# Two MLP openings moved into the last batch of the attention ahead of them, tokens loaded earlier, one square root per batch

## The diff under test

- The tokens of batch 0 of each MLP are loaded, normed and turned in the last batch of the attention ahead: in REAR of `attention0` between the third output and the projections, through banks 2 and 3; in `attention1` in the last group's 20 steps (statistics at step 4, root at 7, apply at 8, turns at 10, 12, 14, 16). The first matmul of the MLP then waits for the attention's last bank (`O3`) instead.
- Raw tokens of later batches go to three new buffers in RA (`raws`), up to two batches ahead; the applied halves still go to `nt`. SP's order of loads changes with it: in REAR four halves behind the first residual; before the last group of `attention1` two halves, two more after its last projection; the accumulators (`onto`) behind `stored`.
- Statistics and root are made once a batch (4 tiles) instead of twice (2 tiles each): one table load for the root and one back to Gelu. Group 0 is written out, batch by batch, instead of a loop.
- In `attention0` the norm of the next batch is split: statistics before the values, apply before the third query projection; the root on ACT follows `p_hi_(b, 0)`, with an exponential of one column behind it; the context is split before the third maxima instead of after. POOL's low parts of the output weights go behind the second probabilities of batch 0.

```diff
...
+        yT_, g_, *ahead_ = cut(RA, [2 * KT * B * S, 2 * 4 * S] + 3 * [HALF * D])
+        yT = yT_.rearrange("p (b h k n) -> p b h k n", b=B, h=2, k=KT)
...
+        raws = [nt, gf] + [ahead_[(q - 1) % 3] for q in range(2, 2 * B)]
+        halves = [nt, gf] + (2 * B - 2) * [nt]
...
+            def tokens_ahead(L, q):
+                sp.dma_start(raws[q], tokens((x1, x2)[L.index])[:, q // 2, (q % 2) * HALF:(q % 2 + 1) * HALF, :])\
+                    .then_inc(nt_loaded[q % 4], 16)
...
+                        if kind == REAR and t == 0:
+                            wait_apart(sp, (w0_qo, 2 * KT + ONE))
+                            for q in range(4):
+                                tokens_ahead(LAYERS[0], q)
...
+                        if last and c == G - 1:
+                            wait_apart(sp, (pb_full, at(0, b, USES, use1(f"R{G - 1}", last) + 1)),
+                                       (parted[0][1], at(0, b, 32, 32)), (parted[1][1], at(0, b, 32, 32)))
+                            for q in range(2):
+                                tokens_ahead(LAYERS[1], q)
...
+                    for q in (2, 3):
+                        sp.wait_ge(pb_full, at(0, B - 1, USES, use1("O3", True) + 1))
+                        tokens_ahead(L, q)
                     sp.wait_ge(stored1, 16 * TT * B + ONE)
...
-                for q in range(2 * B):
-                    if q > 1:
-                        sp.wait_ge(t_full, 4 * B * L.index + 2 * q + ONE)
-                    sp.dma_start(gf if q == 1 else nt,
-                                 mid[:, q // 2, (q % 2) * HALF:(q % 2 + 1) * HALF, :]).then_inc(nt_loaded[q % 2], 16)
-                    for b in {2: (0, 1), 3: (2, 3)}.get(q, ()):
-                        sp.dma_start(acc_[:, b * TT * D:(b + 1) * TT * D].rearrange("p (t d) -> p t d", d=D),
-                                     left[:, b, :, :]).then_inc(acc_loaded, 16)
+                dst = tokens((xm, out)[L.index])
+                def onto(b):
+                    sp.dma_start(acc_[:, b * TT * D:(b + 1) * TT * D].rearrange("p (t d) -> p t d", d=D),
+                                 left[:, b, :, :]).then_inc(acc_loaded, 16)
+                onto(0)
+                onto(1)
+                for q in range(4, 2 * B):
+                    if q > 4:
+                        sp.wait_ge(normed, applied(L, q - 3) + ONE)
+                    tokens_ahead(L, q)
+                    if q == 5:
+                        onto(2)
+                        onto(3)
...
+                        if kind == FRONT and c == 1:
+                            weights_lo(1)
...
-                weights_lo(1)
...
+                    if ahead:
+                        sqrt(b + 1)
+                        act.activation(cols[:, NPAR + 3:NPAR + 4], cols[:, NPAR:NPAR + 1], ACT.Exp)
                     values(b, kind)
                     q_hi(b, "Q3", kind, b)
-                    if ahead:
-                        sqrt(b + 1)
                     p_hi_(b, 1)
+                    if ahead:
+                        context(b, kind)
...
+                    else:
+                        sqrt_mlp(LAYERS[0], 0)
...
+                    else:
+                        turned_mlp(LAYERS[0], 0, 0, 2)
+                        turned_mlp(LAYERS[0], 0, 1, 3)
                     p_hi_(b, 3)
                     o_hi_(b, 2)
...
                         o_hi_(b, 3)
+                        turned_mlp(LAYERS[0], 0, 2, 2)
+                        turned_mlp(LAYERS[0], 0, 3, 3)
...
+                            if last and c == G - 1:
+                                if i == OPEN_NORM + 3:
+                                    sqrt_mlp(LAYERS[1], 0)
+                                if i in OPEN_TURN:
+                                    turned_mlp(LAYERS[1], 0, OPEN_TURN.index(i), 2 + OPEN_TURN.index(i) % 2)
...
                     if ahead:
-                        sqrt(b + 1, 0)
+                        sqrt_mlp(L, b + 1)
                     gelu(1)
-                    if ahead:
-                        turned(b + 1, 0)
                     gelu(2)
                     if ahead:
-                        turned(b + 1, 1)
-                        sqrt(b + 1, 1)
+                        turned_mlp(L, b + 1, 0)
+                        turned_mlp(L, b + 1, 1)
                     gelu(3)
                     if ahead:
-                        turned(b + 1, 2)
-                        turned(b + 1, 3)
...
+            def norm_stats(L, nb):
+                before = applied(L, 2 * nb - 1) if nb else 4 * B * L.index
+                for h in range(2):
+                    q = 2 * nb + h
+                    dve.wait_ge(nt_loaded[q % 4], 16 * (2 * L.index + q // 4 + 1) + ONE)
+                    for t in range(HALF):
+                        op = dve.bn_stats(stats[:, HALF * h + t, :], raws[q][:, t, :])
+                op.then_inc(normed, 1)
+                wait_apart(dve, (normed, before + 1 + ONE))
+                for t in range(TT):
+                    op = dve.bn_aggr(mv[:, t, :], stats[:, t, :])
+                if L.index == 0:
+                    op.then_inc(var_ready, 1)
+                else:
+                    op.then_inc(normed, 1)
+                    dve.wait_ge(normed, before + 2 + ONE)
+                    dve.tensor_tensor(sdev[:, :], mv[:, :, 0], mv[:, :, 0], ALU.mult).then_inc(normed, 1)
+                    dve.wait_ge(normed, before + 3 + ONE)
+                    dve.tensor_tensor(mv[:, :, 1], mv[:, :, 1], sdev[:, :], ALU.add).then_inc(var_ready, 1)
+            def norm_inverse(L, nb):
+                wait_apart(dve, (sd_ready, at(base(L, 1), nb, 1, 1)))
+                dve.reciprocal(rstd[:, :], sdev[:, :]).then_inc(normed, 1)
+            def norm_apply(L, q):
+                wait_apart(dve, (normed, applied(L, q - q % 2) - 1 + ONE))
+                if q > 2:
+                    wait_apart(dve, (t_full, at(base(L, 4), 0, 4, 2 * q)))
+                for t in range(HALF):
+                    i = HALF * (q % 2) + t
+                    dst, src = halves[q][:, t, :], raws[q][:, t, :]
+                    if L.index == 0:
+                        op = dve.tensor_scalar(dst, src, mv[:, i, 0:1], rstd[:, i:i + 1], ALU.subtract, ALU.mult)
+                    else:
+                        op = dve.tensor_scalar(dst, src, rstd[:, i:i + 1], None, ALU.mult)
+                op.then_inc(normed, 1)
...
+                    if ahead:
+                        norm0_stats(b + 1)
                     values(b, kind)
                     if behind:
                         projected(b, 0, "pO0", kind, 1)
+                    if ahead:
+                        norm0_apply(b + 1)
                     q_lo(b, "Q3", kind)
-                    if ahead:
-                        norm0(b + 1)
                     p_lo_(b, 1)
+                    if ahead:
+                        context(b + 1, "nC", kind)
                     less_max(b, 2)
-                    if ahead:
-                        context(b + 1, "nC", kind)
                     inv_sum(b, 2)
                     if behind:
...
+                    else:
+                        norm_stats(LAYERS[0], 0)
...
+                    if not ahead:
+                        norm_inverse(LAYERS[0], 0)
+                        norm_apply(LAYERS[0], 0)
+                        norm_apply(LAYERS[0], 1)
+                        turned_mlp(LAYERS[0], 0, 0, 2)
+                        turned_mlp(LAYERS[0], 0, 1, 3)
...
+                            if last and c == G - 1:
+                                if i == OPEN_NORM:
+                                    norm_stats(LAYERS[1], 0)
+                                if i == OPEN_NORM + 4:
+                                    norm_inverse(LAYERS[1], 0)
+                                    norm_apply(LAYERS[1], 0)
+                                    norm_apply(LAYERS[1], 1)
+                                if i - 1 in OPEN_TURN:
+                                    turned_mlp(LAYERS[1], 0, OPEN_TURN.index(i - 1), 2 + OPEN_TURN.index(i - 1) % 2)
...
+                    if ahead:
+                        norm_stats(L, b + 1)
                     gelu(0)
                     if ahead:
-                        norm(b + 1, 0)
+                        norm_inverse(L, b + 1)
+                        norm_apply(L, 2 * b + 2)
                     gelu(1)
-                    if ahead:
-                        turned(b + 1, 0)
                     gelu(2)
                     if ahead:
-                        turned(b + 1, 1)
-                        norm(b + 1, 1)
+                        turned_mlp(L, b + 1, 0)
+                        norm_apply(L, 2 * b + 3)
+                        turned_mlp(L, b + 1, 1)
                     gelu(3)
                     if ahead:
-                        turned(b + 1, 2)
-                        turned(b + 1, 3)
+                        turned_mlp(L, b + 1, 2)
+                        turned_mlp(L, b + 1, 3)
...
```

(39 more changed lines are left out.)

152 lines of the change are left out of this document (59 added, 93 removed).

## What the kernel has to compute

```python
# layer 0: queries from x, keys and values from ctx
x = layer_norm(hidden, ln1_w, ln1_b)
q, k, v = x @ q_w + q_b, ctx @ k_w + k_b, ctx @ v_w + v_b      # split in 16 heads
out = softmax(mask(q k^T * scale)) v
hidden = out @ cproj_w + cproj_b + hidden
y = gelu(layer_norm(hidden, ln2_w, ln2_b) @ fc_w + fc_b) @ proj_w + proj_b
xm = hidden + y
# layer 1: queries from xm; keys and values from [ctx, xm]
att = softmax(mask(q k^T / 32)) v
att = att @ out_w + out_b + xm
out = gelu(rmsnorm(att, postnorm_w) @ mlp_w1 + mlp_b1) @ mlp_w2 + mlp_b2 + xm
```

## Where the time went without the edit

| | us |
|---|---|
| median of 3 runs | 1924.19 |
| lowest, highest | 1913.62, 1928.75 |
| profiled execution | 1917.38 |
| its span in the trace | 1915.6 |
| PE busy | 1655.5 |
| DVE, ACT, POOL busy | 1000.4, 724.8, 540.7 |

### One profiled run, no edit

The page is one execution under the profiler, slowest core; times in us unless marked ns, Lnnn a source line. Parts: engine busy times, 40 slices in busy tenths (PEclk is TensorE's granted clock), DMA queues, the critical chain, the costliest instruction groups (busy, mean ns, idle before and its releaser), DMA issues.

```text
span 1915.6 us, 23461 instructions
## 1 busy us (share of the span) xinstructions
PE 1655.5 (86%) x6993; PEld 1239.4 (65%) x6993; DVE 1000.4 (52%) x1628; ACT 724.8 (38%) x1280; POOL 540.7 (28%) x543
## 2 busy tenths in 40 slices
PE   5787895689999998888988898988886489999998
PEld 4676774567778786555665565656542367787887
DVE  4565563464333335577766756775774355433333
ACT  3433331452111111367556646763675153111111
POOL 2232146202231314233323423351365400404000
PEclk9797798799999998798988999999976699999999
DMA  5011014400010124323223223222220420101001
GB/s 171 1 39 61 22 47 135 143 33 26 19 36 9 54 102 136 99 82 117 60 77 88 81 70 95 92 81 70 71 81 11 149 77 22 44 0 44 0 28 59
DMA packets 60722, 126.03 MB, mean 66 GB/s; under 512 B 10397, under 2 KB 10722, under 8 KB 60642
## 3 DMA queue, kind: packets, MB, share of 16 engines
q1 hardware_dynamic: 53602, 102.08, 16.6%
q0 software_dynamic: 7040, 23.07, 4.0%
HBM read 90.25 MB, written 34.60 MB: 65 GB/s over the span
## 4 chain that ended last, share of the span: by engine, by line
PE 68%; DVE 13%; issue 7%; ACT 5%; DMA 4%; POOL 2%; SPq 1%; DVEq 0%; ACTq 0%; POOLq 0%
PE bank L1965 17%; PE bank L1977 17%; PE bank L1830 5%; PE bank L1865 3%; DVE RA L1362 3%; PE bank L1826 3%; PE bank L1880 3%; DVE FA L1397 3%; PE bank L1921 3%; PE bank L1881 3%; PE bank L1843 2%; PE bank L1636 2%; PE bank L1660 2%; DMA FA<-after_att 2%; PE bank L1711 2%
## 5 line engine op out<-in xcount | busy, mean ns | idle before, releaser
L1965 PE MATMUL bank<-RA,W 128*128 (+1 forms) x1536 | 379.3, 399 | 9.7 <-DVE RA L1362 8.9
L1977 PE MATMUL bank<-W,RA 128*128 128x512 f32 x1536 | 383.1, 401 | 4.7 <-DVE RA L1362 4.3
L1965 PEld LDWEIGHTS bank<-RA,W 128*128 128x128 f32 x1536 | 290.3, 190 | 83.1 <-issue 13.1
L1977 PEld LDWEIGHTS bank<-W,RA 128*128 128x128 f32 x1536 | 289.4, 190 | 78.3 <-DVE RA L1362 9.9
L805 POOL TENSOR_TENSOR RA<-FA,RA 128x512 fp32r<-128x512 f32 (+1 forms) x160 | 216.9, 1359 | 422.2 <-ACT FA L1038 421.9
L1362 DVE TENSOR_TENSOR RA<-FA,RA 128x512 fp32r<-128x512 f32 (+2 forms) x308 | 266.1, 865 | 73.3 <-ACT FA L1038 59.7
L1111 ACT ACTIVATE FA<-bank,cols 128x512 f32<-128x512 f32 x128 | 88.2, 689 | 513.7 <-PE bank L1965 513.5
L1037 ACT ACTIVATE RA<-bank 128x512 fp32r<-128x512 f32 (+1 forms) x320 | 192.3, 601 | 174.4 <-PE bank L1865 168.3
L1553 DVE CAST RA<-FA 128x512 fp32r<-128x512 f32 x128 | 61.5, 480 | 369.2 <-ACT FA L1111 369.2
L1397 DVE TENSOR_REDUCE FA<-bank 128x1 f32<-128x512 f32 x256 | 169.2, 685 | 69.1 <-PE bank L1843 67.9
L1038 ACT ACTIVATE FA<-bank 128x512 f32<-128x512 f32 (+1 forms) x320 | 191.4, 598 | 0.0
(11 more groups left out here) (144 smaller groups left out, 1900.1 us busy)
## 6 DMA issues: line engine op xcount, KB each, us to landing
RA<-k_parts SPq DMA_DIRECT2D x96, 144.0 KB
FA<-after_layer SPq DMA_DIRECT2D x12, 1024.0 KB, 6.0
...
```

The costliest lines, as they stand in the source:

```text
L1965: op = pe.matmul(bank[FC1_BANK[i]][:, :], W[:, slot, a, k, i * P:(i + 1) * P], yT[:, d, k, ds(b * S, S)], start=(k == 0 and a == 0 and d = ...
L1977: op = pe.matmul(bank[4 + t][:, :], gs[:, a, i, t * P:(t + 1) * P], W[:, slot + 1, d, i, :], start=(i == 0 and a == 0 and d == 0), stop=(i ...
```

## A guess before measuring

PE bounds the kernel (chain ends on it for 68%), so its idle time, mainly the two MLP openings, can be won. Terms -8.5 - 2.4 + 8 - 32.3 + 8.5 - 27.6 = -54.3 take 1917.4 to 1863 us, range 1836 to 1894.

## Measured

Faster: a run takes 3.1% less time than it did.

The changed kernel takes 1864.24 us (median of four runs, 1855.71 to 1864.40), the kernel before 1923.85 beside it: ratio 0.969, interval 0.9648 to 0.9732. Four further runs of the same code (experiment 11) gave 0.9697 (0.9667 to 0.9727).

The account below looks back on a forecast made before the run.

Parts of the forecast that it names:

- C: Last batch of the first attention: early token loads +3, applies and turns ahead of the last probabilities +5; +8 us.
- A: First batch of the first attention: PE's waits for POOL's weights and for the context go, V's copy comes later; -8.5 us.
- B: Two loop batches of the first attention: context wait goes, new wait for V's copy and keys; -1.2 each, -2.4 us.
- D: Opening and group 0 of the first MLP: opening hidden, new DVE wait of 2.8 in middle batches; -32.3 us.
- E: Last head group of the second attention: stall of about 4 for tokens plus half of ACT's added 9.3; +8.5 us.
- F: Opening and group 0 of the second MLP: opening hidden, first batch waits about 5 for tokens; -27.6 us.
- 1: Rival: moved work lies in the open in both attentions' last steps, loop batches gain nothing; 1878 us, chance 0.10.
- 5: Rival: SP reaches early token loads too late, DVE waits as long as before; 1883 or 1900 us, chance 0.04.
- 2: Rival: DVE waits for late accumulators at the first MLP batch's end, 8 to 9 per layer; 1880 us, chance 0.10.
- 3: Rival: statistics before the first Gelu don't delay PE, four middle batches take 25.5 instead of 29.6; 1847 us, chance 0.07.
- 4: Rival: each moved apply waits for a whole POOL split, 1.32 instead of 0.55; 1869 us, forecast including it 0.66.
- 6: Rival: PE held at 1.2 GHz through group 0 of both MLPs, +183, 2046 us; slower has chance 0.03.

Follow-up runs that it names:

- experiment 11: The changed kernel run again without edits, beside the kernel before; 1862.13 us, ratio 0.9697.
- experiment 3: Changed kernel with the second MLP's first norm and turns moved behind the second attention's last projection, tokens still prefetched; 1866.88 us, ratio 0.9714.
- experiment 2: Changed kernel with only POOL's four low halves of the output weights put back ahead of the first probabilities; one execution, first-batch stretch 91.9 us.
- experiment 1: Changed kernel with the first attention's edits undone: output weights' low halves, next batch's norm and context copy back in their old places; 1871.20 us, ratio 0.9736.
- experiment 5: Changed kernel with the next batch's four statistics behind the first Gelu split on DVE instead of ahead of it; 1848.17 us, ratio 0.9637.
- Experiment 4: Changed kernel with the first MLP's first norm and turns moved behind the first attention's last projection, tokens still prefetched; 1871.61 us, ratio 0.974.
- experiment 9: Kernel with the late second opening (no root, turns or norm in the last head group) plus four tiny ACT activations there; that stretch 0.9 over 39.75 us.
- experiment 8: Changed kernel with four tiny activations and their table loads added on ACT behind the last head group's root; that stretch 5.9 over 40.85 us.

## Review

### Why the prediction was right, point by point

The mechanism, two serial openings taken off PE's path at a price in the stretches that cover them, was right. The total, 1863 against 1864.24, is nearer than the steps, and that is luck: the terms were off by +3.2, -4.8, -0.4, +4.4, -7.1 and -1.7, and these cancel in part. The base counts too: the median moved by 59.6, the profiled executions by 61.7, and 54.3 was forecast.

**C** was right to its parts, 2.8 and 4.8 for 3 and 5, and repeats (43.7 to 45.8 in eight executions). **The openings** were right: 1.01 and 1.14 for 1.3 and 1.0, and experiments 3 and 4 show that it is the chain as much as the load that was hidden.

**A** and **B** together were forecast at -10.9 and came out at -10.7 to -13.5 in ten executions of this order; apart they vary more, A from -4.1 to -8.3 and B from -3.9 to -7.8. A's step "V waits for two table loads, I count 1" was too small: 3.60 at the first output matmuls, and the keys still wait 3.6 in two pieces. POOL's half of the term is right by its wait (3.67 in experiment 2 for 3.71). In B, by the waits up to the keys (21.5 before, 20.1 after), the step's -1.2 a batch holds. What it left out is the clock. The first loop batch before, after, and with the old order in experiment 1:
```profile
129.83:202.45 72.62, 60.72 (x298) 52.01 (x296) 40.64 (x77) 24.89 (x41) 17.72 (x20) 0.81 0.15 48
...
124.67:192.71 68.04, 57.25 (x298) 49.07 (x296) 40.52 (x78) 25.31 (x42) 17.77 (x20) 0.90 0.16 51
...
129.14:201.65 72.51, 60.73 (x297) 52.01 (x296) 40.62 (x77) 24.87 (x41) 17.70 (x20) 0.81 0.16 48
```
PE's busy time for the same matmuls of both loop batches falls from 119.7 to 114.4, which is 5.3 of B's 7.2; it is 114.0 to 117.3 in the ten executions, and 119.8 again with the old order, so that this gain comes with the edit, though its size changes. It stands in rows of unchanged work, such as 12 query matmuls at 195.25 in 3.69 us that take 2.97 now; why the old order costs clock there stays open.

**D**: the mechanism, DVE's statistics ahead of the first Gelu split, was right, and moving them (experiment 5) gives most of the time back. Its size was 2.67 and 4.71 where 2.8 was taken for both, and the term did not count that PE's clock falls in the wait: the 12 matmuls behind take 5.37 and 4.33 instead of 3.0. The extra 2.05 of the first wait is the bias sums, 4.54 instead of 2.49 for four, while POOL still splits weights. Experiment 4, where POOL is done before, has 2.66 at that place.

**E** was mis-sized, 8.5 for 1.4 (1.4 to 3.9 in nine executions). Its stall of 4 did not come: DVE was late enough by itself that the tokens were there. The room was read too small as well: the window of the earlier trace rows begins 7 us before the group and ends 5 before its end. Cut at the group, before:
```profile
1431.75:1471.22 39.47, 25.79 (x69) 11.01 (x69) 20.89 (x18) 23.64 (x47) 30.84 (x26) 0.73 0.08 20
```
POOL is busy 30.84 of 39.5 us, not 36.17 of 41, and ACT has 15.8 free, not 12. And half of ACT's time was taken to lie in the open, where ACT took 5.6 us more for 0.9 (experiment 9); another 6.5 on top of the change cost 3.3 to 5.9 (experiment 8). **F**'s first batch was right as a sum, 33.96 for 33.5, by parts that cancel: 6.72 of waiting for 5, 2.29 of lowered clock for 1.5, and 24.95 for the rest, which was taken as 27.

Of the signs that were named, the openings, the waits of DVE, the later projections and, at 7.1 us instead of 8 to 9, the earlier keys came; the softmax steps that take 8 longer did not. One of the two signs of being wrong was there: in four of the six batches above the clock isn't back at 1.00. It cost little. PE is busy 27.51, 26.78, 27.23 and 26.58 us in them, 7.3 more in all than four times the 25.20 of the first batch.

Of the rivals, 1 and 5 did not happen: E stayed under its term, C on it, and the statistics of the last head group begin without a wait for tokens. 2 did not happen: the first batch moves 301 GB/s, not the 155 of before, and the bias sums wait for no transfer. 3 did not happen in this order; in experiment 5 the four middle batches sum to 110.5, with the change 121.1, where the rival has 102. 4, the lock, shows in E: four applies take 5.21 beside POOL, 1.30 each, and 1.68 in all in experiment 3 behind the projections:
```profile
1470.01 1.68 DVE L1256 TENSOR_SCALAR FA<-FA,rstd 128x512 f32<-128x512 f32 x4 [0.16 <-DVE rstd L1243]
```
That is 0.88 more for each, between the 0.55 that the prediction reckoned and the 1.32 of the rival's "whole split", and most of it lay under cover. The Trainium skill ("SBUF — State Buffer", "Who interferes with whom") also names sums of two SBUF operands among what contends with GpSimd's reads; the bias sums, 1.14 beside POOL and 0.62 alone, agree. 6 did not happen: the lowest clock in group 0 is 0.90.
